# Last four down units of the first chunk in high and low parts, no fourth matmul in the first steps, state additions moved between steps

**Trace summary.** How to read it: one execution, slowest core, us unless ns; L and a number is a source line. 1 busy time by engine, 2 the same in 40 slices (tenths; PEclk the granted TensorE clock), 3 DMA queues, 4 the chain that set the end, 5 groups by cost and what they waited for, 6 DMA issues and landing times.

```text
span 224.3 us, 7499 instructions; the slowest of 8 cores (222.7 to 224.3 us)
## 1 busy us (share of the span) xinstructions
PE 219.0 (98%) x3045; PEld 194.1 (87%) x3045; DVE 106.8 (48%) x465; ACT 107.6 (48%) x640; POOL 1.6 (1%) x11
## 2 busy tenths in 40 slices
PE   7889999999999999999999999999999999999996
PEld 6779898998888888888888898888888988888885
DVE  0498716577776346545454455454442222222221
ACT  3366602477776445556554454555543333333331
POOL 2000000000000000000000000000000000000000
PEclk9999999999999999999999999999999999999998
DMA  5997000075000000630000001000000010000010
GB/s 145 258 257 297 1 0 0 9 199 181 0 3 6 0 3 3 114 123 4 1 3 3 0 3 51 3 0 4 3 1 3 3 47 3 3 0 3 4 35 15
DMA packets 5126, 10.04 MB, mean 45 GB/s; under 512 B 818, under 2 KB 2276, under 8 KB 4708
## 3 DMA queue, kind: packets, MB, share of 16 engines
q1 hardware_dynamic: 4948, 9.47, 14.9%
q10 hardware_dynamic: 144, 0.09, 0.2%
HBM read 8.48 MB, written 1.07 MB: 43 GB/s over the span
## 4 chain that ended last, share of the span: by engine, by line
PE 91%; DMA 3%; DVE 3%; SPq 1%; issue 1%; ACT 1%
PE up L447 38%; PE rec L447 36%; PE acc L447 17%; DMA w_raw<-w_in 3%; DVE w_lo L887 1%; SPq L396 1%; DVE u L1012 1%; DVE hs_first L1023 0%; ACT w_hi L744 0%; DVE x L1088 0%; PE spare L447 0%; DVE hs_lo L1041 0%; ACT spare L829 0%; SPq L392 0%; DVE hit L936 0%
## 5 line engine op out<-in xcount | busy, mean ns | idle before, releaser
L1093 DVE TENSOR_TENSOR state_parts<-spare,state_parts 128x8 f16<-128x8 f32 x255 | 42.4, 166 | 97.2 <-ACT spare L829 97.1
L829 ACT ACTIVATE spare<-rec 128x8 f32<-128x8 f32 x256 | 41.5, 162 | 91.6 <-PE rec L447 91.6
L447 PE MATMUL rec<-state_parts,wh_hi 128*128 128x8 f16 (+1 forms) x1036 | 65.4, 169 | 0.3 <-ACT spare L829 0.2
L447 PE MATMUL rec<-state_parts,wh_lo 128*128 128x4 f16 x1020 | 64.5, 168 | 0.0
L447 PEld LDWEIGHTS rec<-state_parts,wh_lo 128*128 128x128 f16 x1020 | 42.2, 96 | 20.1
L447 PE MATMUL up<-ones 128*128 128x256 f32 x233 | 47.2, 308 | 0.0
L823 ACT ACTIVATE state_parts<-rec 128x8 f16<-128x8 f32 x255 | 43.9, 172 | 4.4 <-PE rec L447 4.4
L447 PEld LDWEIGHTS rec<-state_parts,wh_hi 128*128 128x128 f16 x1036 | 42.8, 96 | 0.6 <-issue 0.4
L447 PEld LDWEIGHTS up<-ones 128*128 128x128 f32 x233 | 32.7, 188 | 0.0
L447 PE MATMUL up<-x_hi,w_hi 128*128 128x256 f32 x120 | 30.6, 313 | 0.6 <-DVE u L1012 0.4
L447 PE MATMUL up<-x_lo,w_hi 128*128 128x256 f32 x120 | 29.0, 300 | 0.0
(11 more groups left out here) (102 smaller groups left out, 188.8 us busy)
## 6 DMA issues: line engine op xcount, KB each, us to landing
w_raw<-w_in SPq DMA_DIRECT2D x14, 256.0 KB, 8.5
gate_bc<-scratch SPq DMA_DIRECT2D x3, 1024.0 KB, 7.5
x<-x_in SPq DMA_DIRECT2D x4, 256.0 KB, 8.2
out<-x SPq DMA_DIRECT2D x6, 128.0 KB, 2.4
w_raw<-w_in SPq DMA_DIRECT2D x2, 128.0 KB, 3.7
small<-s_in SPq DMA_DIRECT2D x1, 256.0 KB, 10.5
out<-x SPq DMA_DIRECT2D x2, 96.0 KB, 2.0
small<-s_in ACTq DMA_DIRECT2D x1, 92.0 KB, 3.9
```

Of the source, the lines that this page charges most:

```text
L447: return pe.matmul(dst, w, v, start=start, stop=stop, skip_group_check=True)
L829: act.activation(state(t), z(t), ACT.Tanh, scale=1.0 / Z_SCALE).then_inc(h_done, 1)
L1093: dve.tensor_tensor(low_part(t), state(t), high_part(t), ALU.subtract).then_inc(h_lo_done, 1)
```

**Starting point.**

| what | before |
|---|---|
| time, median of 3 runs | 226.27 us (225.33 to 309.27) |
| profiled execution: its time / span of the profiled core | 226.06 us / 224.3 us |
| spans of the 8 cores | 222.7 to 224.3 us, granted clock 0.997 to 1.000 |
| PE busy | 219.0 us (98%) |
| DVE, ACT busy | 106.8 us (48%), 107.6 us (48%) |
| chain that ended last | PE 91%, DMA 3%, DVE 3% |
| first high part of a state on ScalarE | begins at 39.0 us |

**Computes.**

```python
# mixture of experts with a shared expert, added to x
shared = (silu(x @ sw1.T) * (x @ sw3.T)) @ sw2.T                # hidden 512
s = sigmoid(x @ router_w.T + t_emb @ router_t_w.T)             # 8 experts
...                                                            # the two best by s + router_bias, gates normalised
routed = sum_e combine[:, e] * (gelu(x @ rw1[e].T) @ rw2[e].T)  # hidden 128 each
x = x + (shared + routed) / 3
# recurrence over 256 time steps, added to x
xW = x @ Wx + b
h[t] = tanh(h[t-1] @ Wh + xW[t])                               # (sequences, 256), h[-1] = cond
out = x + h
```

**Change tried.** The down units 8 to 11 of the first chunk are computed from high and low parts: ScalarE splits their weights and hidden values, VectorE makes both low parts, and TensorE runs three matmuls on fp32r operands where it ran one whole matmul. Their weights were split during the steps and are now split ahead of them. `MORE_STEPS` goes from 8 to 0, so that every step has three matmuls beside the recurrent ones. The states are added at the first step of a window in which the tables give VectorE no mixture work, in place of every 16th step plus 3; the splits done beside steps avoid those steps. In VectorE's list three more operations of the later routing stand ahead of the second residual, and two half_silu come two places earlier. ScalarE runs a sigmoid on one column, for its table, ahead of the second scores.

```diff
--- before.py
+++ after.py
@@ -79,8 +79,11 @@
-FIRST_SPLITS = [(place(f"T{i}"), place(f"T{i}") + 2 * UNIT_COLS) for i in (4, 6, 8, 10, 12, 14, 0, 2)]
-LATER_SPLITS = ([(place(f"D{b}"), place(f"D{b}") + UNIT_COLS) for b in range(BLOCKS)]
+
+WHOLE_D = 8
+FIRST_SPLITS = ([(place(f"T{i}"), place(f"T{i}") + 2 * UNIT_COLS) for i in (4, 6, 8, 10, 12, 14, 0, 2)]
+                + [(place(f"D{b}"), place(f"D{b}") + UNIT_COLS) for b in range(WHOLE_D, BLOCKS)])
+LATER_SPLITS = ([(place(f"D{b}"), place(f"D{b}") + UNIT_COLS) for b in range(WHOLE_D)]
                 + [(WX + k * DIM, WX + (k + 1) * DIM) for k in range(KT)])
 SPLITS = FIRST_SPLITS + LATER_SPLITS
 FIRST_X = 2
@@ -90,7 +93,6 @@
 GROUP = 16
 GROUPS = STEPS // GROUP
-ADD_SLOT = 3
 TURN_STEP = 1
@@ -132,7 +134,7 @@
 RATE, INPUT_RATE = 3, 2
-MORE_STEPS = 8
+MORE_STEPS = 0
 BLOCK_STEPS, INPUT_STEPS, IDLE_STEPS = plan()
@@ -175,17 +177,25 @@
 PE_WORK, ACT_WORK, DVE_WORK = zip(*([{}] * 3 if c == 0 else work_tables(c) for c in range(CHUNKS)))
+def add_steps():
+
+    return [next(t for t in range(n * GROUP + 1, (n + 1) * GROUP - 2) if not any(t in DVE_WORK[c] for c in range(CHUNKS)))
+            for n in range(1, TIME // GROUP)]
+
+
+ADD_STEPS = add_steps()
+
+
 def later_tables():
-    wants = [(("split", len(FIRST_SPLITS) + b), BLOCK_STEPS[1][UNITS.index(f"D{b}") * UNIT_MMS]) for b in range(BLOCKS)]
-    wants += [(("split", len(FIRST_SPLITS) + BLOCKS + k), INPUT_STEPS[1][BIAS_MMS]) for k in range(KT)]
+    wants = [(("split", len(FIRST_SPLITS) + b), BLOCK_STEPS[1][UNITS.index(f"D{b}") * UNIT_MMS]) for b in range(WHOLE_D)]
+    wants += [(("split", len(FIRST_SPLITS) + WHOLE_D + k), INPUT_STEPS[1][BIAS_MMS]) for k in range(KT)]
     wants += [(("part_x", (c - FIRST_X) * KT + k), BLOCK_STEPS[c][0]) for c in range(FIRST_X, CHUNKS) for k in range(KT)]
     act, dve = {}, {}
     t = 0
     for what, by in wants:
-        while (any(t in ACT_WORK[c] for c in range(CHUNKS)) or any(t + 1 in DVE_WORK[c] for c in range(CHUNKS))
-               or (t + 1) % GROUP == ADD_SLOT):
+        while any(t in ACT_WORK[c] or t + 1 in DVE_WORK[c] for c in range(CHUNKS)) or t + 1 in ADD_STEPS:
             t += 1
         assert t + 2 <= by, (what, t, by)
         act[t], dve[t + 1] = what, what
@@ -200,17 +210,17 @@
 ).split()
 FIRST_ACT = (
     "x0 squash0 split0 scores0 squash1 split1 squash2 split2 squash3 split3 squash4 split4 squash5 x1 split5 split6 "
-    "split7 squash6 squash7 squash8 squash9 bias squash10 wh squash11 wx scores1 gelu"
+    "split7 squash6 squash7 squash8 squash9 bias squash10 split8 squash11 split9 part8 split10 part9 split11 part10 part11 wh wx sigmoid scores1 gelu"
 ).split()
 FIRST_DVE = (
     "low_x0 half_silu0 product0 cond pick time_bias first_route0 low0 first_route1 first_route2 first_route3 "
-    "first_route4 half_silu1 first_route5 first_route6 product1 low1 first_route7 first_route8 half_silu2 "
-    "first_route9 first_route10 product2 low2 first_route11 first_route12 half_silu3 first_route13 first_route14 "
+    "first_route4 half_silu1 first_route5 first_route6 product1 low1 half_silu2 first_route7 first_route8 "
+    "first_route9 first_route10 product2 low2 half_silu3 first_route11 first_route12 first_route13 first_route14 "
     "product3 low3 first_route15 first_route16 first_route17 first_route18 first_route19 first_route20 "
     "first_route21 low4 low_x1 split_gates low5 low6 low7 product4 product5 product6 product7 bias product8 "
-    "product9 product10 product11 wh residual0 later_route0 later_route1 later_route2 later_route3 later_route4 later_route5 "
-    "later_route6 later_route7 later_route8 later_route9 later_route10 later_route11 residual1 later_route12 "
-    "later_route13 later_route14 later_route15 later_route16 later_route17 later_route18 later_route19 "
+    "low8 product9 product10 low9 rest8 product11 low10 rest9 low11 rest10 rest11 wh residual0 later_route0 later_route1 later_route2 later_route3 later_route4 later_route5 "
+    "later_route6 later_route7 later_route8 later_route9 later_route10 later_route11 later_route12 "
+    "later_route13 later_route14 residual1 later_route15 later_route16 later_route17 later_route18 later_route19 "
     "later_route20"
 ).split()
@@ -236,7 +246,7 @@
         def sem(name):
             return ctx.enter_context(nc.semaphore(name))
-        probe = sb("probe", [P, 1])
+        probe = sb("probe", [P, 3])
         w_raw = sb("w_raw", [P, W_COLS])
         w_hi = sb("w_hi", [P, W_COLS], F32R)
         w_lo = sb("w_lo", [P, W_COLS], F32R)
@@ -322,6 +332,8 @@
         score_done = sem("score_done")
         router_step = [sem(f"router_step{i}") for i in range(2)]
         left_done = sem("left_done")
+        first_part_done = sem("first_part_done")
+        first_rest_done = sem("first_rest_done")
         comb_turned = [sem(f"comb_turned{i}") for i in range(2)]
         comb_copied = sem("comb_copied")
         up_done = sem("up_done")
@@ -555,12 +567,22 @@
             def down_whole(b, halves):
-                pe.wait_ge(hs_done, b + 1)
+
                 col = place(f"D{b}")
-                pe.wait_ge(w_loaded[piece_of(col)], 16)
+                if b < WHOLE_D:
+                    pe.wait_ge(hs_done, b + 1)
+                    pe.wait_ge(w_loaded[piece_of(col)], 16)
+                else:
+                    low_ready(col)
+                    pe.wait_ge(first_rest_done, b - WHOLE_D + 1)
                 for m in halves:
-                    ins = mm(first_sums[m], w_raw[:, col + m * P:col + (m + 1) * P], hs_first[:, b, :],
-                             b == 0, b == BLOCKS - 1)
+                    cols = slice(col + m * P, col + (m + 1) * P)
+                    if b < WHOLE_D:
+                        ins = mm(first_sums[m], w_raw[:, cols], hs_first[:, b, :], b == 0)
+                    else:
+                        mm(first_sums[m], w_hi[:, cols], hs_hi[b % 6][:, :])
+                        mm(first_sums[m], w_lo[:, cols], hs_hi[b % 6][:, :])
+                        ins = mm(first_sums[m], w_hi[:, cols], hs_lo[b % 6][:, :], False, b == BLOCKS - 1)
                     if m == 0 and b == BLOCKS - 1:
                         ins.then_inc(left_done, 1)
                     if m == KT - 1:
@@ -793,6 +815,10 @@
                     act.wait_ge(block_done, c * BLOCKS + b - 5)
                 act.copy(hs_hi[b % 6][:, :], hs[b % 4][:, :]).then_inc(hs_hi_done, 1)
+            def first_part(b):
+                act.wait_ge(hs_done, b + 1)
+                act.copy(hs_hi[b % 6][:, :], hs_first[:, b, :]).then_inc(first_part_done, 1)
+
             def high_x1(c, k):
                 act.wait_ge(x1_done, c * KT + k + 1)
                 if c > 1:
@@ -831,7 +857,7 @@
             act.dma_start(small[:, 0:WH], s_in[:, 0:WH]).then_inc(small_loaded, 16)
             act.wait_ge(probe_set, 1)
-            act.activation(probe[:, :], probe[:, :], ACT.Sigmoid)
+            act.activation(probe[:, 0:1], probe[:, 0:1], ACT.Sigmoid)
             for what, n in map(parted, FIRST_ACT):
                 if what == "x":
                     split_x(n)
@@ -845,9 +871,14 @@
                     split_bias()
                 if what == "scores":
                     scores(n)
+                if what == "part":
+                    first_part(n)
+                if what == "sigmoid":
+
+                    act.activation(probe[:, 1:2], probe[:, 1:2], ACT.Sigmoid)
                 if what == "gelu":
-                    act.activation(probe[:, :], probe[:, :], ACT.Gelu)
+                    act.activation(probe[:, 2:3], probe[:, 2:3], ACT.Gelu)
                 if what == "squash":
                     squash(0, n)
             act.wait_ge(input_done, 1)
@@ -1041,6 +1072,11 @@
                 dve.tensor_tensor(hs_lo[b % 6][:, :], hs[b % 4][:, :], hs_hi[b % 6][:, :].bitcast(F32), ALU.subtract
                                   ).then_inc(hs_lo_done, 1)
+            def first_rest(b):
+                dve.wait_ge(first_part_done, b - WHOLE_D + 1)
+                dve.tensor_tensor(hs_lo[b % 6][:, :], hs_first[:, b, :], hs_hi[b % 6][:, :].bitcast(F32), ALU.subtract
+                                  ).then_inc(first_rest_done, 1)
+
             def residual(c, m):
                 if c == 0 and m == 0:
                     dve.wait_ge(left_done, 1)
@@ -1117,6 +1153,8 @@
                     half_silu(0, n)
                 if what == "product":
                     product(0, n)
+                if what == "rest":
+                    first_rest(n)
                 if what == "residual":
                     residual(0, n)
             state_low(0)
@@ -1128,8 +1166,8 @@
                 later(t)
                 if t == TURN_STEP + 1:
                     copy_gates()
-                if t >= GROUP and t % GROUP == ADD_SLOT:
-                    add_states(t // GROUP - 1)
+                if t in ADD_STEPS:
+                    add_states(ADD_STEPS.index(t))
             add_states(TIME // GROUP - 1)
```

**Forecast.** TensorE was taken to set the end where the change acts; 0.6 (down units) + 0.6 (steps) + 0.1 us (additions) = 1.3 us off 226.27 us gives 225.0 us, with 8 chances in 10 for 224.1 to 226.1 us.

**After the run.** Run time went down by 0.53%.

The changed kernel takes 224.92 us (median of 20 runs) against 226.08 us for the kernel before (20 runs); the ratio is 0.9947 with a 95% interval of 0.9929 to 0.9965, so 1.2 us faster (0.8 to 1.6 us).

A forecast was written before the change was run, and what follows sets the result against it.

The forecast's parts named there:

- Down units: Units 8 to 11, first chunk: eight whole matmuls of 0.43 us become three of 0.12 us each, saving 0.6 us.
- The price on VectorE: Eight subtractions of 0.35 to 0.42 us, some 3.1 us, should fit into 3.65 us idle before the first residual.
- The strongest way to a slower kernel: Product, copy, subtraction of units 8 to 11 end late; 0.5 us wait each, 2 us against 1.3 gained: 227.0 us.
- Eight steps: First eight steps: three matmuls take 0.708 us a step, four 0.778 us, so 0.6 us less, nothing added later.
- Moved additions: Additions of states on VectorE: one held up a step by about 0.3 us; moving them brings 0 to 0.3 us.

**Why the prediction was right, and which term was mis-sized.**

The main cause: TensorE's list got shorter where TensorE sets the time, by 0.62 us in the first chunk's last down units (10.82 to 10.20 us between the last gate spread and the input matmuls, on all 8 cores within 0.01 us) and by 0.56 us in the first eight steps (6.22 to 5.66 us). With the whole matmuls put back alone that stretch was 10.82 us again and the steps stayed at 5.66 us; with the fourth matmuls put back alone the steps were 6.22 us again and the stretch stayed at 10.20 us. The time fell from 226.08 to 224.92 us, ratio 0.9947 (0.9929 to 0.9965), so by 1.2 us; forecast were 225.0 us and 1.3 us less, 0.6 us for each of the two and 0.1 us for the moved additions.

- **Down units, 0.6 us forecast: 0.62 us.** The step was that a whole matmul of 0.43 us becomes three of 0.12 us. The rows after show starts 0.12 us apart, with a longer one where TensorE changes from the one kind to the other (28.29 to 28.59 us). The Trainium skill, page "FP8 and Floating Point Precision", section "TensorE Precision Notes", has true FP32 as four passes through the array; the trace nearly agrees, 0.43 us for a whole matmul being 3.6 times the 0.12 us of one on fp32r operands.
- **The price on VectorE, forecast to fit into its idle time: it did.** The eight subtractions took some 2.7 us, where 3.1 us were counted; VectorE's wait before the first residual shrank from 3.65 to 1.00 us, and TensorE shows no wait for a high or low part. The strongest way to a slower kernel, a wait of 0.5 us at each of the four units, didn't come about: the first low part began at 26.96 us and took 0.42 us, and TensorE's first matmul of unit 8 began at 28.29 us; the last two low parts were done at 29.39 us, ahead of TensorE's next unit at 29.99 us.
- **Eight steps, 0.6 us forecast: 0.56 us.** One matmul is 0.12 us of TensorE, but 0.07 us of a step. The forecast took the 0.07 us from step lengths and gave no reason for it; it said that TensorE sets the end where the change acts, which is so of a step with four and not of one with three. With two matmuls with ones in each of the last steps, a step took 0.71 us, as with three, and with four 0.77 us. The weight load that needs the state's new high part begins 0.05 us after it in steps with two and three, and 0.13 us after it in steps with four, where TensorE's other work is still ahead of it. So the chain of the state (tanh, subtraction, recurrent matmuls) sets the steps with three, and taking out a further matmul brought nothing.
- **Moved additions, 0.1 us counted of 0 to 0.3 us: mis-sized, 0.2 us.** With the other two parts undone, one step on each core went from 0.98 to 0.77 us; in the changed kernel the two steps concerned took 0.20 us less. The mechanism was the one forecast: an addition beside one other operation fits, and one held up a step. What the forecast did not have is why: that addition stood behind an operation of VectorE that began 0.28 us late. Put back at every 16th step plus 3 in the changed kernel, the additions cost nothing that the time shows (ratio 0.9939, 0.9907 to 0.9970), since the late operation no longer met one. The late operation is always the 188th or the 444th instruction of VectorE's list, whatever stands there, so what moving the additions brings hangs on what the list has at these two places.
- **What no term had.** The later steps together took 0.49 us less, 0.3 us more than the moved additions explain. Of this 0.06 us is a second late operation, at the 444th place of VectorE's list, where the changed kernel has a state's subtraction that waits 0.2 us for ScalarE anyway; 0.07 us are longer gaps on TensorE near 53 us in the kernel before, and 0.04 us is one step behind the first eight. The rest is open.

The stretches after the start sum to 1.67 us, the timed runs give 1.2 us (0.8 to 1.6 us). The start differs between the cores of one execution by 1.3 to 1.6 us, and the slowest core counts: it blurs every timed difference of this size. So the runs with one part undone could give ratios of 0.9999 and 0.9946, where the rows give both parts nearly the same. The mean span of the eight cores, which doesn't hang on the core that started last, shows each part: against the run with the additions put back alone (222.19 us) it was 0.7 us longer with the fourth matmuls put back (222.87 us) and 0.4 us longer with the whole matmuls put back (222.59 us). That the timed gain came within 0.1 us of the forecast is thus in part luck; the two main terms, each within 0.05 us in its own stretch, are not.

**What to carry to other kernels.**

Price a change of some tenths of a microsecond by the stretch it acts on, on all cores, and not by the span: here the two stretches that it shortened repeated within 0.01 to 0.05 us from core to core, while the start varied by over 1 us. Where the whole must be timed, the mean span of the cores scatters less than the slowest core. Ask of every step of a recurrence whether the chain or the filling work sets its length; here work above the chain's slack cost time, work below it was free, and taking it away brought nothing. An operation in the last gap of a tight step cost nothing here until the one ahead of it was late, so put it where the engine is otherwise free.

**What the runs showed of the hardware.**

**The clock fell in steps that held less, and came back in steps that held more.** With two matmuls with ones in a step, TensorE's granted clock fell from 1.00 to 0.50, from 2.4 to 1.2 GHz, on a core that had held 1.00 through the steps with three and four; on all eight cores a step with two went from 0.71 to 0.85 us. Busy time by stretch (PE, PEld, DVE, ACT, POOL, then the granted clock), first of that core, with the steps with two beginning near 197 us:

```profile
192.00:196.00 4.00, 4.00 (x63) 3.77 (x62) 0.86 (x6) 1.35 (x12) 0.00 (x0) 1.00 0.02 4
196.00:200.00 4.00, 4.00 (x64) 3.11 (x62) 0.97 (x6) 1.26 (x11) 0.00 (x0) 1.00 0.00 0
200.00:202.00 2.00, 2.00 (x27) 1.51 (x24) 0.50 (x3) 0.74 (x6) 0.00 (x0) 0.82 0.04 8
202.00:204.00 2.00, 2.00 (x30) 1.81 (x29) 0.53 (x3) 0.49 (x4) 0.00 (x0) 0.50 0.00 0
```

A second core of the same run lost its clock much earlier, behind a gap of 0.91 us for which no releaser is shown, and kept 0.50 through the steps with three matmuls. It had 1.00 again near 229 us, in the third of four steps that held six matmuls (four with ones, two of the mixture), and kept it through the steps with four behind them (timeline, then stretches):

```profile
53.78 0.24 PE L459 MATMUL rec<-state_parts,wh_hi 128*128 128x8 f16 x4 [0.91 <-issue]
```

```profile
54.00:56.00 2.00, 2.00 (x25) 1.84 (x25) 1.20 (x6) 1.42 (x9) 0.00 (x0) 0.71 0.04 12
56.00:60.00 4.00, 4.00 (x45) 3.62 (x44) 1.84 (x8) 1.87 (x12) 0.00 (x0) 0.50 0.00 0
...
228.00:229.00 1.00, 1.00 (x7) 0.96 (x6) 0.16 (x1) 0.05 (x1) 0.00 (x0) 0.54 0.00 0
229.00:230.00 1.00, 1.00 (x16) 0.96 (x15) 0.17 (x1) 0.25 (x2) 0.00 (x0) 1.00 0.00 0
230.00:240.00 10.00, 10.00 (x161) 9.46 (x160) 2.19 (x13) 3.17 (x26) 0.00 (x0) 1.00 0.08 28
```

So the steps with three held either level here, whichever they came to; at 0.50 they took 1.07 us. The Trainium skill, page "TensorE: Matmul & The Clock Gate", section "What's actually happening", has the throttled clock as the default that activity releases, with 1.2 and 2.4 GHz as the two states; the stretches agree, with 0.50 and 1.00 and mixed values only where a change falls inside a stretch.

**Operations start late with no wait shown, at fixed places of the instruction lists.** VectorE begins an operation 0.26 to 0.28 us late ("issue") on all 8 cores of a kernel, and each time it is the 188th or the 444th of its instructions in the trace, 256 apart: both in the kernel before, the 188th in the changed one, the 444th with the fourth matmuls put back. With the whole matmuls put back alone a state's subtraction, which waits 0.2 us for ScalarE anyway, stands at both places, and nothing is late. A transfer of 8 KB of instructions begins 0.6 to 1.0 us behind the start of each late operation. On TensorE it is one matmul near 53 us, always the same of its list, on some cores only: 0.1 to 0.4 us late in the kernel before, in the changed one and with the additions put back, 0.91 and 1.48 us on the two cores that lost their clock behind it. Where it is late, it begins 1.2 to 1.6 us behind the end of a transfer of 16 KB of instructions. The traces so point to the loading of instructions; no run varied that alone, and the cause is not shown.
